# A fused attention and feed-forward layer on eight cores: the first cycle's gate phase in another order on three engines, and two pairs of stores moved ahead of the transposes of x

## The diff under test

In C0 the lists of TensorE, ScalarE and VectorE are rearranged; nothing is added to them or taken away. On TensorE den2.0 and den2.1 come one and two units later, q3 comes ahead of v3 and of g13, and den3.0 and den3.1 come three units later. On ScalarE ek2 stands right behind rc1.1, and eq2, ek3 and eq3 are placed between other units. On VectorE the work of pairs 2 and 3 is spread out as far as h22. On SyncE the stores of the g and u tiles 9 and 10 leave g17 and g19 and stand at q3, ahead of the transposes of group 2's x. As SyncE follows TensorE's list, the transposes, which stand at q3, are now ahead of the ring loads, which stand at g13.

```diff
 PE_C0 = ("w0 hk2 wa1 den0.0 wb1 den0.1 wc1 hv2 hq2 ty0 ty1 ty2 ty3 k3 "
-         "g0 g1 den1.0 g2 den1.1 g3 g4 g5 g6 g7 g8 g9 g10 den2.0 g11 den2.1 "
-         "g12 v3 g13 g14 q3 g15 g16 g17 den3.0 g18 den3.1 g19 g20 g21 g22 g23")
+         "g0 g1 den1.0 g2 den1.1 g3 g4 g5 g6 g7 g8 g9 g10 g11 den2.0 g12 q3 "
+         "den2.1 g13 v3 g14 g15 g16 g17 g18 g19 g20 den3.0 g21 den3.1 g22 g23")
 ACT_C0 = ("ek0 eq0 xk2 ek1 rc0.0 rc0.1 eq1 sqa0 sqa1 ey0 ey1 xv2 ey2 ey3 xq2 "
-          "s0 s1 rc1.0 s2 rc1.1 s3 ek2 s4 s5 s6 s7 eq2 s8 s9 s10 rc2.0 ek3 "
-          "s11 rc2.1 s12 s13 s14 eq3 s15 s16 s17 rc3.0 s18 rc3.1 "
-          "s19 s20 s21 s22 s23")
+          "s0 s1 rc1.0 s2 rc1.1 ek2 s3 s4 s5 eq2 s6 s7 s8 ek3 s9 s10 s11 "
+          "rc2.0 s12 rc2.1 s13 s14 eq3 s15 s16 s17 s18 s19 s20 rc3.0 s21 "
+          "rc3.1 s22 s23")
 DVE_C0 = (
...
-          "sv1.1 h1 stc1 nu1.0 nu1.1 h2 of1.0 h3 of1.1 "
-          "h4 kphi2 sk2.0 h5 sk2.1 kv2 sv2.0 h6 sv2.1 h7 qphi2 h8 dr2.0 "
-          "dr2.1 h9 stc2 nu2.0 nu2.1 h10 of2.0 kphi3 h11 of2.1 sk3.0 h12 "
-          "sk3.1 kv3 sv3.0 h13 sv3.1 h14 qphi3 h15 dr3.0 dr3.1 h16 stc3 "
-          "nu3.0 nu3.1 h17 of3.0 h18 of3.1 h19 h20 h21 h22 h23")
+          "sv1.1 h1 stc1 nu1.0 nu1.1 h2 of1.0 h3 of1.1 h4 kphi2 sk2.0 h5 "
+          "sk2.1 h6 kv2 qphi2 h7 sv2.0 h8 sv2.1 h9 dr2.0 dr2.1 h10 stc2 "
+          "nu2.0 nu2.1 h11 kphi3 h12 of2.0 h13 of2.1 sk3.0 h14 sk3.1 h15 kv3 "
+          "qphi3 h16 sv3.0 h17 sv3.1 h18 dr3.0 dr3.1 h19 stc3 nu3.0 nu3.1 "
+          "h20 h21 of3.0 h22 of3.1 h23")
...
+                if kind == "q" and a == NPR - 1 and sg == 1:
+                    for M in (9, 10):
+                        store_gu("g", M)
+                        store_gu("u", M)
                 if kind == "q" and a == NPR - 1 and sg + 1 < NSG:
                     x_transpose(sg + 1)
...
-                elif sg == 0 and (m < 5 or 8 <= m < 11):
-                    store_gu("g", m + (4 if m < 5 else 1))
-                    store_gu("u", m + (4 if m < 5 else 1))
+                elif sg == 0 and m < 5:
+                    store_gu("g", m + 4)
+                    store_gu("u", m + 4)
+                elif sg == 0 and m == 8:
+                    store_gu("g", 11)
+                    store_gu("u", 11)
                 if sg == 0 and m == 6:
                     for n in range(W_STEPS, W_STEPS + NR):
                         load_ring(n)
```

## The computation

```python
x = layernorm(x + attn(x))      # x: 16 x 2048 x 1024, 16 heads of 64
x = layernorm(x + ffn(x))
# attn: q, k, v = x @ w_qkv; q = elu(q) + 1; k = elu(k) + 1
#   for two decays per head (0.7, 0.97): out[t] = d*out[t-1] + in[t]
#     num = q * scan(k * v);  den = sum over the head of q * scan(k)
#   concat(num_fast/den_fast, num_slow/den_slow) @ w_out
# ffn: (silu(x @ wg.T) * (x @ wu.T)) @ wd.T, int32 weights / 127, hidden 3072
```

## The kernel as it stood

| | before |
|---|---|
| time, median of 3 runs | 1661.52 us (1661.51 to 1687.51) |
| profiled execution, time | 1659.97 us |
| span of its slowest core | 1658.4 us |
| TensorE matmuls busy | 1601.0 us, 97% |
| VectorE busy | 913.6 us, 55% |
| ScalarE busy | 698.3 us, 42% |
| granted TensorE clock, mean of the eight cores | 0.991 to 0.994 |

### Profiler output for the unedited kernel

One profiled execution on the slowest core, in us unless ns is written; L12 is line 12 of the kernel. 1 busy time (PEld: TensorE's weight loads), 2 busy tenths in 40 slices (PEclk: granted clock), 3 DMA queues, 4 the chain that ended last, 5 costly groups with the idle time before them and its releaser, 6 DMA issues.

```text
span 1658.4 us, 23248 instructions; the slowest of 8 cores (1648.5 to 1658.4 us)
## 1 busy us (share of the span) xinstructions
PE 1601.0 (97%) x7394; PEld 722.6 (44%) x7394; DVE 913.6 (55%) x1166; ACT 698.3 (42%) x812; POOL 80.6 (5%) x148
## 2 busy tenths in 40 slices
PE   5899899999999999999999999999999999999998
PEld 2444344444444444444444444444444444444443
DVE  4988664456645674447645477355764556521212
ACT  3536651355513654216542265324561365411312
POOL 3011001100000100001000010000100000000000
PEclk9999999999999999999999999999999999999999
DMA  9999999988569566566565586464764654353831
GB/s 146 230 210 228 209 207 252 207 243 227 166 164 222 178 187 175 159 174 191 169 188 158 160 220 169 157 178 140 220 186 154 177 153 165 127 160 92 279 118 51
DMA packets 161448, 298.35 MB, mean 180 GB/s; under 512 B 67123, under 2 KB 67124, under 8 KB 161332
## 3 DMA queue, kind: packets, MB, share of 16 engines
q1 hardware_dynamic: 140596, 242.34, 49.2%
q0 software_dynamic: 20736, 54.54, 18.7%
HBM read 276.89 MB, written 46.14 MB: 195 GB/s over the span
## 4 chain that ended last, share of the span: by engine, by line
PE 84%; ACT 6%; SPq 3%; issue 2%; DMA 2%; DVE 2%; ACTq 0%; DVEq 0%
PE C_ps L886 17%; PE D_ps L886 16%; PE A_ps L868 11%; PE C_ps L1012 8%; PE D_ps L1012 8%; PE D_ps L989 6%; PE C_ps L989 6%; PE B_ps L868 5%; ACT junk L1130 1%; ACT L1167 1%; PE B_ps L949 1%; DMA ring<-wo_s 1%; SPq L582 1%; DMA wu_s<-wu_buf 1%; ACT sgb L1167 1%
## 5 line engine op out<-in xcount | busy, mean ns | idle before, releaser
L886 PE MATMUL C_ps<-y1T,wg_buf 128*128 128x512 bf16 x1488 | 352.2, 379 | 11.0 <-ACT sgb L1167 11.0
L886 PE MATMUL D_ps<-y1T,wu_buf 128*128 128x512 bf16 x1488 | 352.5, 380 | 0.0
L1307 DVE TENSOR_TENSOR hbuf<-D_ps,sgb 128x512 bf16<-128x512 f32 x192 | 130.8, 684 | 204.2 <-PE D_ps L886 109.9
L1167 ACT ACTIVATE sgb<-C_ps,cv_sb 128x512 bf16<-128x512 f32 x192 | 129.2, 687 | 248.2 <-PE C_ps L886 244.9
L886 PEld LDWEIGHTS C_ps<-y1T,wg_buf 128*128 128x128 bf16 x1488 | 144.6, 98 | 190.4 <-issue 18.5
L886 PEld LDWEIGHTS D_ps<-y1T,wu_buf 128*128 128x128 bf16 x1488 | 145.9, 98 | 176.7 <-issue 1.9
L1130 ACT ACTIVATE junk<-work,stat 128x1024 bf16<-128x1024 f32 x60 | 68.8, 1147 | 345.4 <-DVE stat L1288 217.8
L1012 PE MATMUL C_ps<-ring,hbuf 128*128 128x512 bf16 x624 | 185.6, 379 | 0.0
L1012 PE MATMUL D_ps<-ring,hbuf 128*128 128x512 bf16 x624 | 185.6, 379 | 0.0
L868 PE MATMUL A_ps<-xT,wq_buf 128*128 128x512 bf16 x800 | 182.7, 382 | 0.2 <-issue 0.2
L989 PE MATMUL C_ps<-ring,concat 128*128 128x512 bf16 x456 | 137.2, 383 | 4.1 <-DMA ring<-wo_s 4.1
(11 more groups left out here) (185 smaller groups left out, 1411.4 us busy)
## 6 DMA issues: line engine op xcount, KB each, us to landing
wg_buf<-wg_s SPq DMA_DIRECT2D x84, 512.0 KB, 4.0
wu_buf<-wu_s SPq DMA_DIRECT2D x84, 512.0 KB, 4.6
ring<-wd_s SPq DMA_DIRECT2D x150, 256.0 KB, 3.0
wq_buf<-wq_s SPq DMA_DIRECT2D x72, 512.0 KB, 3.8
ring<-wo_s SPq DMA_DIRECT2D x112, 256.0 KB, 3.1
out<-work POOLq DMA_DIRECT2D x28, 512.0 KB, 8.0
xy<-x POOLq DMA_DIRECT2D x32, 256.0 KB, 18.6
ring<-wd POOLq DMA_DIRECT2D x32, 256.0 KB, 12.5
```

The lines of the kernel that those rows point to most:

```text
L886: m = t.matmul(ps[:, U % 2 * 512:U % 2 * 512 + 512], wbuf[:, woff + ki * 128:woff + (ki + 1) * 128], y1T[:, ki * ST:(ki + 1) * ST], start= ...
L1167: s.activation(sgb[U % 4][:], C_ps[:, U % 2 * 512:U % 2 * 512 + 512], AF.Silu, scale=cvap("inv127")).then_inc(a_sil, 1)
L1307: v.tensor_tensor(hbuf[:, a * ST:(a + 1) * ST], D_ps[:, U % 2 * 512:U % 2 * 512 + 512], sgb[U % 4][:], OP.mult).then_inc(v_h, 1)
```

## A guess before measuring

The prediction took TensorE to bound the stage: 1661.5 us, less 7 us of gaps, plus 2 us of new wait, gives 1656.5. It forecast 1657 us, range 1649 to 1666, with 0.98 for within 2%.

## On the chip

Change in run time: +0.4%.

| | before | after |
|---|---|---|
| ratio of times, after to before | | 1.004, 95% interval 1.0024 to 1.0055 |
| median of 8 executions | 1660.34 us | 1676.47 us |
| profiled execution, time | 1659.97 us | 1667.24 us |
| span of its slowest core | 1658.4 us | 1665.7 us |
| TensorE matmuls busy | 1601.0 us | 1600.8 us |

The change made the kernel 0.4% slower, some 7 us.

The account below looks back on a forecast made before the run.

Parts of the forecast that it names:

- The gate phase: TensorE's stops up to 256.29 us: most gaps go and small new ones come, an estimated gain of 7 us.
- gap of 3.09 us behind VectorE's product h: TensorE's stop behind an h product: drawing pairs 2 and 3 out takes VectorE's burst from before h6.
- that of 2.86 behind the reciprocal: TensorE's stop of 2.86 us, one of the three largest gaps, 7.7 us in all; most gaps were expected to go.
- The pair of table switches: On ScalarE ahead of s3: placing ek2 right behind rc1.1 drops a pair of table switches; no separate size given.
- stays much as it is: Existing wait of 4.09 us for a ring tile, with half-speed matmuls behind it: claimed to stay nearly unchanged.
- 2 us of new wait: Ring loads behind stores and transposes, issued at about 245 to 252 us, just ahead of the k group: estimated 2 us.
- The slower case named beforehand: Transposes still need 18 us behind the stores; out-projection waits 10 us for first ring tiles, runs slow behind: 1668 us.

## Looking back

### Why the prediction was wrong

**The main cause.** From about 200 to 300 us, through the gate phase and the out-projection behind it, it is when the transfers land, and not TensorE's gaps, that sets the length of this stage. The new lists do shorten TensorE's gate phase, from the first gate unit (g0) to the first projection of the next cycle (k0), by 7.6 us on the mean of the cores. But alone, with SyncE's order as before, they leave the time about where it was (ratio 1.0006, 0.9971 to 1.0042; by the medians at most 3 us less). The change also puts SyncE's waits for four casts, and the transposes of x, ahead of 14 weight loads, which go out at 247.2 us instead of 213.6. Through that the 15th weight tile of the out-projection lands 6.3 us later, counted from g0, and TensorE, there sooner, stands 12.6 to 17.6 us for it instead of 0.4 to 4.1. With those loads alone put ahead again, the changed kernel took 1660.3 us, the time of before. With 3 MB of loads that nobody needs yet taken out of the stage, it took 1649.5 us, 0.7% less than before.

**The gate phase: right.** The prediction had TensorE's gaps worth 7 us; the cores' mean from g0 to k0 fell from 105.2 to 97.6 us. The gap of 3.09 us behind VectorE's product h and that of 2.86 behind the reciprocal went, as argued. The pair of table switches went too, two loads of 1.28 us on ScalarE, but the exponentials that were moved there (ek2, two of some 1.05 us) now stand ahead of the next Silu: the two Silu gaps of 1.00 and 1.71 us became one of 2.90.

**The step that failed: "stays much as it is".** The prediction said of the existing wait of 4.09 us for a weight tile of the out-projection (a ring tile) that it stays much as it is, and it subtracted the gate phase's gain from the whole time. But a wait that a transfer ends is no constant. The 15th tile landed 138.4 us after g0 before, on the mean of the cores; had it still done so, TensorE, there some 7 us earlier, would just have waited that much longer. The wait was the sign that the next limit lay right behind the gaps, and hardly anything of their 7 us could come out at the end. The three engines' new lists alone, with SyncE's order as before, show it: from one group's g0 to the next took 199.8 us, against 199.7 before, with the waits now before the transposes (5.0 to 7.5 us).

**The term that was mis-sized: 2 us of new wait.** The prediction saw that the ring loads now stood behind the transposes and the stores, and asked only whether the first of them would be in time. They were: the out-projection's first 14 tiles cost no wait on any core. What was late was the 15th: it landed 144.7 us after g0, 6.3 us later than before. So the stop grew from 2.7 to 15.7 us on the mean of the cores, 6.3 from the late landing and the rest from the early TensorE. From the landing to the next g0 took another 0.7 us more (62.0 against 61.3), in which matmuls ran behind the stop at a granted clock of 0.50 (1.2 GHz; 1.01 us for two instead of 0.59). The stage is 7.0 us longer, 6.3 and 0.7, and that is the 7 us measured: of TensorE's gain nothing is left.

**The slower case named beforehand** came to nearly the right time, 1668 us, by a wait of 10 us at the first ring tiles and transposes that still need 18 us. Neither came: the wait was 15.7 us, at the 15th tile, and the transposes took 12.85 us to issue. That its time was near is luck in part.

**Why the tile was late.** SyncE works in order, and a wait ahead of a store holds back all that stands behind it: 24.6 us of waits for casts lie between 207.8 and 234.1 us, and only four issues in 26 us. The Trainium skill states in "DMA: Bandwidth & Descriptors" (Anatomy of one DMA — SWDGE (gpsimd) path) that the DMA engines do not wait on semaphores, such a wait is made by the issuing sequencer before it dispatches. The trace agrees, with these waits on SyncE. But the 15th tile's own load was not held back: it was issued 119.8 us after g0, before and after. It was slow to land, 24.9 us instead of 18.6, as what used to move earlier now moved beside it or just ahead of it: with the 14 loads put first again it landed in 15.3 us, and with the six loads of later tiles, 3 MB, moved behind it, it was issued 12 us sooner and landed in time. That SyncE's waits left the engines less to move fits: from 208 to 260 us 11.6 MB per core on the mean, against 12.1 before and 12.4 with the loads put first (rate times length of the stretches). At the 245 GB/s that follow, that is 2 to 3.5 us. The rest of the 6.3 us was not taken apart, nor the share of the stores from that of the transposes in the 33.7 us by which the 14 loads went out later. What is shown is that putting the loads first brings the time back; on the mean of the cores it brings back 4 of the 7 us of this stage. The stores moved alone, in the kernel before, made the time 1663.1 us against 1661.4, within the interval of nothing.

**Why the order could not help.** Wherever room was made for one transfer, another was late: with the ring loads first, the transposes by 7.8 to 11.1 us; with tiles 12 to 14 behind the 15th ring tile, the down-projection's casts by 10.1 to 11.3 us. These casts are issued by GpSimd, which waited 23.1 us for stores on SyncE's queue that were issued about as before and took some 33 us to land. The Trainium skill, "DMA: Bandwidth & Descriptors" (Issuing engines are not separate DMA queues), states that transfers started by any engine run on the same 16 DMA engines and interleave. The trace agrees: in 18 us of the stop after the change, packets of GpSimd's queue took 58% of the 16 engines' time and those of SyncE's 48%.

**What confirms it.** Taking the same 3 MB out of the stage gave 1654.1 us with the old lists and 1649.5 with the new. Only there are the new lists clearly worth something: 4.6 us in time and 6.1 from g0 to the next g0, of the 7.6 that the gate phase shows. Most of the rest is a stop of 2.7 to 3.0 us at the next group's first tile on four cores, which the move itself brings. That the transfers' rate is the limit, and not some other wait that these loads hold up, rests on this relief, on the stop that came back in every other order, and on the landing times: 256 KB stores of down-projection weights took 25.8 us after the change and some 13 us once the 3 MB were gone. No run changed the bytes moved in the whole kernel.

### What to carry to other kernels

Before you count a gap on the busiest engine as a gain, look at its next stop for a transfer. If there is one, however short (here 0.4 to 4.1 us), that transfer already comes too late and the gain turns into wait; the stage has to be relieved of bytes first. The DMA engines' busy share does not tell: it was 1.00 from 200 to 300 us in the kernel before and 1.04 with the 3 MB gone, where no such stop was left; the times from issue to landing do. In a queue that works in order, a store that waits for its data is a gate for all that stands behind it; ask of each transfer who needs it next, and let those that nobody needs yet leave the stage altogether, not just move back by a few places.

### What the runs showed of the hardware that was not expected

The DMA engines show as fully busy at very different rates: a share of 1.05 stood beside 304 GB/s from 260 to 270 us and beside 236 GB/s from 280 to 290 us of the same execution, so the share does not tell how much moves. And how long the issuing takes differs threefold: the same 14 loads of 256 KB took SyncE 9.42 us to issue behind the transposes, 13.34 us in the kernel before, and 27.08 us right behind the stores of earlier tiles, with the loads put first. What sets it stays open; it is not the engines' share in the 4 to 7 us ahead of the issue, which was 1.10, 0.65 and 1.04 in this order.
